# One read of x into four 48-lane buffers, with the odd/even split on ScalarE

## The chip, the cores and the metric

One core of one Trainium2 chip runs the whole program. Times are device microseconds (us) of that core; less is better. Several executions of the kernel before are shown, and one more was profiled; spans and positions in time count from the start of the profiled execution.

## What is computed

The input `x` is (4, 48, 128, 128) float32: four images, 48 channels. Four residual layers follow one another, each of the form `x = x + layer(group_norm(x))` with 16 groups of channels. Only the start of the first one matters here:

```
x = x + L0(gn(x))        # 1x1 conv to q,k,v; 3x3 depthwise conv; channel attention; 1x1 projection
x = x + L1(gn(x)); x = x + L2(gn(x))      # scans over rows and over columns, 5-tap convolutions
x = x + L3(gn(x))        # gelu twice, layer norm, depthwise and pointwise gates, projection
```

The group norm of an image needs the mean and variance over the image, so nothing of L0 can be computed for an image before all of it has been read.

## The kernel before

The five engines run programs of their own, ordered by hand with semaphores. Lanes are SBUF partitions. `LO` is lanes 0 to 47 and `HI` lanes 64 to 111; `image` keeps all four images on chip, even columns of a row on LO, odd columns on HI, so that 112 lanes work at once.

**Loading (L375 to L386, L632 to L640).** An image is read in 8 chunks of 16 rows (48 channels x 2048 elements, 384 KB); 32 chunks in all. There are two buffers `rows_in[0]` (in the tile `band`) and `rows_in[1]` (the end of the tile `work`). The sync engine's queue (SP) issues two transfers for a chunk: all columns to LO (L383), and the same rows again, begun one element later, to HI (L385). ScalarE (ACT) then takes every second element of both lane groups in one copy of 112 x 1024 into `image` (L637, `split`) and increments `s_split`; SP may refill the buffer from then on. Two memsets on GpSimd (POOL, L524) zero the lanes 48 to 63 of the buffers first, and SP waits for both (L376).

**Norm of image 0.** VectorE (DVE) first builds weights: `qk_w` and `qk_w2` (L1182, L1186), and 18 products for `v_taps` (L1189), from which the output weights of an image come later; all this waits for POOL to have zeroed those tiles (`s_zero`). Then `x_stats` takes the statistics of each chunk of image 0 (L1133, two instructions), behind its split. `group_norm` (L1143 to L1166) goes back and forth between DVE, TensorE (PE) and ACT. Then ACT normalises the first block of 8 double rows (`stage`, L665), and PE can begin.

**First product phase (`query_keys`, L886 to L929, with 32 pairs).** PE does per pair 24 matmuls of L904 (`conv_pair`) and, for the pair before, 8 of L919 (`gram_pair`). DVE copies each pair out of PSUM (`take_pair`, L1208); `gram_pair(i-1)` needs that copy. The images 1 to 3 are read during this phase: in each of 8 blocks (4 pairs) ACT does one `stage` and then three splits (L683 to L688). From block 2 on `stage(0, n)` waits until the pairs of block n-2 are done. DVE has the statistics of one chunk behind every `take_pair` from 1 to 24 (L1271 to L1274): at `take_pair` i it waits for split 8 + i - 1, and `take_pair` i+1 is queued behind that wait. At pair 29 the norm of images 1 to 3 follows.

After the last chunk SP issues 22 loads of gate constants and 72 of scan weights, used much later. The output weights are first needed in `tap_weights(0)` (L941), in the second product phase.

Of the kernel before, what the change touches and what calls it, by code (L numbers as in the profile page):

```python
# [13 lines left out]
ALU = mybir.AluOpType  # L14
# [3 lines left out]
ds = bass.ds  # L18

NB, C, H, W = 4, 48, 128, 128  # L20
HALF = 64
P = HALF + C
LO, HI = slice(0, C), slice(HALF, P)
K2, J2 = H // 2, W // 2
# [9 lines left out]
IN_COLS = IN_ROWS * W  # L34
LOADS = H // IN_ROWS

BLK = 8
# [3 lines left out]
QK = 2 * C  # L41
# [19 lines left out]


TWO = 2

ONE = C

# [6 lines left out]
WORK = 13488  # L73
# [30 lines left out]
def build(nc, x, qkv_t, v_w, dw_t, dw_v, proj_t, temp, scan_w, scan_b,  # L104
          w1, b1, gamma, beta, gdw, gdw_b, gpw_t, gpw_b, w2, b2,
          ident_c, group_half_c, group_flat_c, saved, flat, out):
    with ExitStack() as ctx:
# [3 lines left out]
        def sem(name):  # L111
            return ctx.enter_context(nc.semaphore(name))
# [17 lines left out]
        band = sb("band", [128, 3 * G, 128])  # L130
# [5 lines left out]
        image_l = image[0:P, :].rearrange("p (g s k j b) -> p g s k j b", g=2, s=2, k=K2, b=2)  # L136
        image_n = image[0:P, :].rearrange("p (g n b) -> p g b n", g=2, b=2)

        def cut(at, dims, parts=128):
            n = 1  # L140
            for m in dims:
                n *= m
            v = work[0:parts, at:at + n]
            if len(dims) == 2:
                v = v.rearrange("p (a b) -> p a b", a=dims[0])
            elif len(dims) == 3:
                v = v.rearrange("p (a b c) -> p a b c", a=dims[0], b=dims[1])
            return v


        rows_in = [band[0:P, :, :].rearrange("p a b -> p (a b)")[:, 0:IN_COLS], cut(WORK - IN_COLS, [IN_COLS], P)]
        blk_z = [cut(i * 2 * ZSUB, [2 * ZSUB], P) for i in range(2)]
        blk_n = [cut((2 + i) * 2 * ZSUB, [2 * ZSUB], P) for i in range(2)]

# [2 lines left out]
        at = 8 * ZSUB  # L157
        qkv_sb = cut(at, [3 * C], P)
# [3 lines left out]
        qk_w2 = cut(at, [2, QK], P)  # L162
        at += 2 * QK
        v_taps = cut(at, [9, P], C)
# [5 lines left out]
        dw_sb = cut(at, [9, 3 * C], P)  # L170
# [4 lines left out]
        v_sb, proj_sb, logits, probs, probs_n, mix_t = (cut(at + i * C, [C], C) for i in range(6))  # L175
        ones = cut(at + 6 * C, [C], QK)
        at += 7 * C
        dwv_sb, temp_sb, col = cut(at, [9], C), cut(at + 9, [1], C), cut(at + 10, [8], QK)
# [8 lines left out]
        at = WORK - KEPT * CHUNK  # L187
# [8 lines left out]
        at = 1024 + G * GW  # L196
# [7 lines left out]
        at = WORK - KEPT * CHUNK  # L204
# [27 lines left out]
        s_gap = sem("s_gap")  # L232
        s_zero = sem("s_zero")
        s_border = sem("s_border")
        s_load = [sem(f"s_load{i}") for i in range(2)]
        s_split = sem("s_split")
        s_stat = sem("s_stat")
        s_dve = sem("s_dve")
# [4 lines left out]
        s_wts = sem("s_wts")  # L243
# [3 lines left out]
        s_qk_sb = sem("s_qk_sb")  # L247
        s_gram = sem("s_gram")
# [5 lines left out]
        s_x1 = sem("s_x1")  # L254
# [118 lines left out]
        def _(sp):  # L373

            rows = x.rearrange("b c h w -> b c (h w)")  # L375
            sp.wait_ge(s_gap, 2)  # L376
            with sp.Fori(0, NB) as b:
                with sp.Fori(0, LOADS // 2) as q:
                    for m in range(2):

                        sp.wait_ge(s_split, b * LOADS + q * 2 + m + 1)
                        src = rows[ds(b, 1), :, ds(q * 2 * IN_COLS + m * IN_COLS, IN_COLS)]
                        sp.dma_start(rows_in[m][LO, :], src.rearrange("b c n -> (b c) n")).then_inc(s_load[m], 16)  # L383
                        src = rows[ds(b, 1), :, ds(q * 2 * IN_COLS + m * IN_COLS + 1, IN_COLS - 1)]
                        sp.dma_start(rows_in[m][HI, 0:IN_COLS - 1],  # L385
                                     src.rearrange("b c n -> (b c) n")).then_inc(s_load[m], 16)  # L386
            gate_consts = [(gdw_sb, gdw.partition_broadcast(128)), (gam_sb, gamma.partition_broadcast(128)),
                           (bet_sb, beta.partition_broadcast(128)), (dwb_sb, gdw_b.partition_broadcast(128)),
# [29 lines left out]
            for i in range(SAVES):  # L418
                sp.wait_ge(s_x1, TWO + (NB - 1) * 2 * NBLK + (i + 1) * 2 * NBLK // SAVES)
                for half, rows in enumerate((LO, HI)):  # L420
                    dst, src = (v.rearrange("p (s n) -> p s n", s=2)[:, :, i * IMG // SAVES:(i + 1) * IMG // SAVES]
                                for v in (saved[0][half, :, 2 * IMG:], image[rows, 2 * IMG:]))
# [90 lines left out]
        def _(pool):  # L513
# [3 lines left out]
                pool_chain.link(nc.gpsimd.memset(v, value))  # L517


            for s, n in ((s_split, TWO), (s_qk_sb, TWO), (s_gram, TWO), (s_x1, TWO),  # L520
                         (s_conv, 2 * NBLK), (s_qk, 4), (s_swap, 1), (s_add, TWO)):
                pool.sem_inc(s, n)
            for m in range(2):
                nc.gpsimd.memset(rows_in[m][32:HALF, :], 0.0).then_inc(s_gap, 1)  # L524
            pool.wait_ge(s_gap, 2)
            for m in range(2):
                ms(blk_n[m], 0.0)
# [23 lines left out]
            n = 0  # L551
# [22 lines left out]
            for t in range(1, 2 * NBLK, 2):  # L574
                pool.wait_ge(s_back[t % GAP], 32 * (t // GAP + 1))
                dst = piece(image if t < HELD else back[t % GAP], t)
# [12 lines left out]
            n = N_BAND + 1  # L589
# [31 lines left out]
        def _(act):  # L621
# [9 lines left out]

            def split(c):  # L632

                m, b, k0 = c % 2, c // LOADS, c % LOADS * BLK
                act.wait_ge(s_load[m], 32 * (c // 2 + 1))
                src = rows_in[m].rearrange("p (k s j q) -> p s k j q", k=BLK, s=2, j=J2)[:, :, :, :, 0]
                nc.scalar.copy(image_l[:, b // 2, :, k0:k0 + BLK, :, b % 2], src).then_inc(s_split, 1)  # L637

            for c in range(LOADS):
                split(c)  # L640
# [231 lines left out]
        def _(pe):  # L872
# [67 lines left out]

            def tap_weights(b):  # L941

                pe.wait_ge(s_sm_v, 5 * b + 5)
                for t in range(9):
                    last = mm(bank_wt[0:P, t * C:(t + 1) * C], v_taps[:, t, :], mix_t, start=True, stop=True)
                last.then_inc(s_sm_t, 1)
# [177 lines left out]
        def _(dve):  # L1124
            chain = Chain(dve, s_dve)
            link = chain.link
            v = nc.vector
# [7 lines left out]
            def group_norm(r, parts, n_stat, c0=0, c1=NB, which=(0, 1, 2)):  # L1135


                with_ones, to_tokens = 2 <= r < 6, r >= 6
                p, c = slice(0, parts), slice(c0, c1)
                q = slice(0, 128) if to_tokens else p  # L1140
                if 0 in which:
                    for b in range(c0, c1):
                        last = v.bn_aggr(mean_var[p, b, :], stat6[p, b, 0:6 * n_stat])  # L1143
                    last.then_inc(s_gn_v, 1)
                if 1 in which:
                    dve.wait_ge(s_gn_mm, 2 * r + 1)
                    link(v.tensor_copy(gn_mean[p, c], bank_gn[p, c]))

                    link(v.tensor_tensor(gn_off[p, c], mean_var[p, c, 0], gn_mean[p, c], ALU.subtract))
                    link(v.tensor_tensor(gn_sq[p, c], gn_off[p, c], gn_off[p, c], ALU.mult))  # L1150
                    v.tensor_tensor(gn_sq[p, c], gn_sq[p, c], mean_var[p, c, 1], ALU.add).then_inc(s_gn_v, 1)
                if 2 in which:
                    dve.wait_ge(s_gn_mm, 2 * r + 2)
                    v.tensor_scalar(gn_var[q, c], bank_gn[q, NB + c0:NB + c1], GN_EPS, None, ALU.add).then_inc(s_gn_v, 1)  # L1154
                    dve.wait_ge(s_gn_std, r + 1)
                    link(v.reciprocal(gn_scale[q, c], gn_std[q, c]))
                    if to_tokens:
                        v.scalar_tensor_tensor(out=gn_shift[:, c], in0=bank_gn[:, 2 * NB + c0:2 * NB + c1], scalar=-1.0,
                                               in1=gn_scale[:, c], op0=ALU.mult, op1=ALU.mult).then_inc(s_gn, 1)
                    elif with_ones:  # L1160
                        link(v.tensor_scalar(gn_scale[p, c], gn_scale[p, c], live_row[:, :], None, ALU.mult))
                        link(v.scalar_tensor_tensor(out=gn_shift[p, c], in0=gn_mean[p, c], scalar=-1.0,
                                                    in1=gn_scale[p, c], op0=ALU.mult, op1=ALU.mult))
                        v.tensor_scalar(gn_shift[p, c], gn_shift[p, c], one_row, None, ALU.add).then_inc(s_gn, 1)
                    else:
                        v.scalar_tensor_tensor(out=gn_shift[p, c], in0=gn_mean[p, c], scalar=-1.0, in1=gn_scale[p, c],  # L1166
                                               op0=ALU.mult, op1=ALU.mult).then_inc(s_gn, 1)
                    dve.wait_ge(s_gn, r + 1)
# [14 lines left out]
                                    ALU.mult)  # L1183
            for side, dx in ((0, 0), (1, 2)):
                for dy, rows in enumerate((LO, HI)):
                    v.tensor_tensor(qk_w2[rows, side, :], qkv_sb[rows, 0:QK], dw_sb[rows, dy * 3 + dx, 0:QK], ALU.mult)  # L1186
            for t in range(9):
                for cols in (LO, HI):
                    last = v.tensor_scalar(v_taps[:, t, cols], v_sb, dwv_sb[:, t:t + 1], None, ALU.mult)  # L1189
            last.then_inc(s_wts, 1)  # L1190
            def x_stats(c):

                dve.wait_ge(s_split, c + 1 + TWO)
                for s in range(2):
                    at = s * SUB + c % LOADS * BN
                    b = c // LOADS
                    last = take_stats(P, b, c % LOADS * 2 + s, image_n[:, b // 2, b % 2, at:at + BN])
                last.then_inc(s_stat, 1)
# [2 lines left out]
                x_stats(c)  # L1201
            dve.wait_ge(s_stat, 1 + LOADS)
            group_norm(0, P, NSTAT, 0, 1)

            def take_pair(pairs, i):
                dve.wait_ge(s_qk, pairs + (i + 1 + 4))
# [123 lines left out]
            for layer in range(2):  # L1330
                if layer:
# [7 lines left out]
                    for t in range(0, 2 * NBLK, 2):  # L1339
# [5 lines left out]
                        last = sums(t)  # L1345
# [191 lines left out]
```

## Time and profile before

| | us |
|---|---|
| median of 3 runs | 2691.73 |
| the runs | 2691.76, 2686.31, 2691.73 |
| profiled execution | 2685.25 |
| its span | 2683.4 |
| PE busy | 2388.4 (89%) |
| DVE busy | 1330.0 (50%) |
| ACT busy | 798.8 (30%) |
| POOL busy | 211.3 (8%) |

The profiled execution is 1.85 us longer than its span. A busy share is a mean over all stages; the change touches the first 215 us alone.

### The profile page before, as it was taken

What the parts mean: (1) busy time and instruction counts of PE and PEld (TensorE: products, weight loads), DVE (VectorE), ACT (ScalarE), POOL (GpSimd) and SP (SyncE); (2) the same over time, 40 slices, a digit from 0 to 9 for tenths busy, and PEclk for the clock granted to TensorE, in tenths of its full rate; (3) what the DMA queues carried; (4) which work ended last, traced back from release to release, by engine and by line L of the source; (5) the groups of instructions that cost most, each with busy time, mean ns of one, the idle gap of its engine ahead of it and who ended that gap; (6) DMA issues with size and microseconds to landing.
All of it is one profiled execution on the core that took longest, in us unless ns stands there. A gap on an engine that the chain in (4) does not pass through costs nothing.

```text
span 2683.4 us, 45712 instructions
## 1 busy us (share of the span) xinstructions
PE 2388.4 (89%) x18588; PEld 2129.1 (79%) x18588; DVE 1330.0 (50%) x3212; ACT 798.8 (30%) x1240; POOL 211.3 (8%) x260
## 2 busy tenths in 40 slices
PE   1999999999999999999999991799999999943785
PEld 1999957956963499999999991799999999942453
DVE  3323344345346544444555558544444555567855
ACT  3533354344245530244002443300441000002441
POOL 2000000000000181000000006300000000000321
PEclk9999999999999999999999996899999999976898
DMA  8840000004000440000000007500000000049734
GB/s 151 154 86 8 1 1 1 1 1 90 6 1 0 94 72 1 1 1 1 1 1 1 1 1 239 126 1 1 1 1 1 1 1 1 1 129 278 240 110 125
DMA packets 80040, 129.89 MB, mean 48 GB/s; under 512 B 10577, under 2 KB 59953, under 8 KB 76945
## 3 DMA queue, kind: packets, MB, share of 16 engines
q1 hardware_dynamic: 72544, 123.36, 19.2%
q10 hardware_dynamic: 7184, 3.84, 0.6%
q8 instruction: 145, 2.38, 0.4%
q14 instruction: 39, 0.31, 0.0%
q0 software_dynamic: 128, 0.01, 0.0%
HBM read 76.85 MB, written 50.33 MB: 47 GB/s over the span
## 4 chain that ended last, share of the span: by engine, by line
PE 82%; DVE 9%; ACT 3%; DMA 2%; SPq 1%; issue 1%; POOL 0%; ACTq 0%; DVEq 0%; POOLq 0%
PE bank L1003 18%; PE bank L1004 16%; PE bank L1005 16%; PE bank L904 14%; PE bank L966 6%; PE bank L919 3%; PE bank L909 3%; DVE stats L1133 3%; ACT work L665 3%; PE bank L1111 2%; DMA work<-in_x 1%; SPq L355 1%; PE bank L1082 1%; DVE band L1252 1%; DVE image L1342 1%
## 5 line engine op out<-in xcount | busy, mean ns | idle before, releaser
L1328 DVE TENSOR_TENSOR image<-bank,image 112x128 f32<-112x128 f32 x2032 | 660.5, 325 | 712.6 <-PE bank L1005 712.6
L1003 PE MATMUL bank<-image,scan_wt 112*112 112x128 f32 x4064 | 810.5, 280 | 9.8 <-ACT image L762 6.7
L1004 PE MATMUL bank<-image,scan_wt 112*112 112x126 f32 x4064 | 771.7, 271 | 0.0
L1005 PE MATMUL bank<-image,scan_wt 112*112 112x126 f32 x4064 | 770.7, 270 | 0.0
L1004 PEld LDWEIGHTS bank<-image,scan_wt 112*112 112x112 f32 x4064 | 581.9, 176 | 0.0
L1005 PEld LDWEIGHTS bank<-image,scan_wt 112*112 112x112 f32 x4064 | 579.4, 176 | 0.0
L1003 PEld LDWEIGHTS bank<-image,scan_wt 112*112 112x112 f32 x4064 | 567.2, 175 | 15.3 <-ACT image L762 7.1
L665 ACT ACTIVATE work<-image,gn_shift,gn_scale 48x567 f32<-48x567 f32 (+5 forms) x384 | 334.9, 905 | 329.4 <-PE bank L909 220.4
L904 PE MATMUL bank<-work 112*128 112x192 f32 x2304 | 422.9, 332 | 10.5 <-issue 10.5
L904 PEld LDWEIGHTS bank<-work 112*128 112x128 f32 x2304 | 374.0, 192 | 12.9 <-issue 12.5
L758 ACT COPY work<-image 48x256 f32 x192 | 80.4, 419 | 686.0 <-PE bank L1005 685.6
L966 PE MATMUL bank<-work 112*48 112x512 f32 x1152 | 260.2, 598 | 10.8 <-DVE image L1264 7.1
L1208 DVE COPY work<-bank 128x384 f32<-128x384 f32 x128 | 71.3, 557 | 347.9 <-PE bank L909 265.9
L966 PEld LDWEIGHTS bank<-work 112*48 112x48 f32 x1152 | 83.5, 124 | 174.1 <-issue 169.9
L1133 DVE BATCH_NORM_STATS2 stats<-image 112x6 f32<-112x512 f32 x228 | 145.6, 682 | 44.6 <-ACT image L637 42.3
L644 ACT ACTIVATE gn_std<-gn_var 128x2 f32<-128x2 f32 (+2 forms) x8 | 1.6, 204 | 496.1 <-DVE gn_var L1154 496.1
L919 PE MATMUL bank<-work 128*96 128x96 f32 x1024 | 108.6, 248 | 3.8 <-DVE work L1208 3.8
L879 PE MATMUL bank<-mean_var,group_half 112*112 112x2 f32 (+2 forms) x12 | 2.6, 283 | 120.2 <-DVE mean_var L1143 120.2
L919 PEld LDWEIGHTS bank<-work 128*96 128x96 f32 x1024 | 99.9, 165 | 4.6 <-DVE work L1208 4.1
L879 PEld LDWEIGHTS bank<-mean_var,group_half 112*112 112x112 f32 x12 | 2.2, 230 | 122.2 <-DVE mean_var L1143 73.2
L760 ACT COPY image<-image x192 | 84.4, 440 | 32.4 <-ACT work L758 32.3
L762 ACT COPY image<-work 48x256 f32 x192 | 78.9, 411 | 16.4
(154 smaller groups left out, 1498.8 us busy)
## 6 DMA issues: line engine op xcount, KB each, us to landing
work<-saved SPq DMA_DIRECT2D x64, 384.0 KB, 9.3
image<-flat_rows SPq DMA_DIRECT2D x4, 3072.0 KB, 18.5
out<-image SPq DMA_DIRECT2D x8, 1536.0 KB, 7.3
flat_rows<-image SPq DMA_DIRECT2D x46, 192.0 KB, 6.5
saved<-image SPq DMA_DIRECT2D x20, 384.0 KB, 8.1
band<-in_x SPq DMA_DIRECT2D x16, 384.0 KB, 5.6
work<-in_x SPq DMA_DIRECT2D x16, 384.0 KB, 5.8
saved<-image SPq DMA_DIRECT2D x8, 768.0 KB, 8.1
```

The source lines that it names most:

```text
L665: last = nc.scalar.activation(dst.rearrange("p (k j) -> p k j", j=J2)[:, :, d[0]:d[1]], src, ACT.Identity, bias=gn_shift[part, b:b + 1], s ...
L758: nc.scalar.copy(swap_tmp[HI], part(LO, 1)).then_inc(s_swap, 1)
L760: nc.scalar.copy(part(LO, 1), part(HI, 0)).then_inc(s_swap, 1)
L904: last = mm(dst, (blk_z, blk_n)[buf][n % 2][:, o:o + 2 * J2], qk_w[buf][:, dy].rearrange("p a b -> p (a b)"), start=(t == 0), stop=(packed ...
L909: last = mm(dst[:, side * QK:(side + 1) * QK], blk_2[n % 2][:, side, sub, o:o + 2 * J2], qk_w2[:, side, :], start=False, stop=(side == 1))
L919: last = mm(bank_gram[0:QK, 0:QK], v, v, start=(i == 0 and c == 0), stop=(i == PAIRS - 1 and c == 3))
L966: last = mm(bank_out[sub][cols, :], weights, data, start=(t < 2), stop=(t >= len(prods) - 2))
L1003: mm(dst, wt[:, 1], src, start=True, stop=False)
L1004: mm(dst[:, 1:J2, :], wt[:, 0], src[:, 0:J2 - 1, :], start=False, stop=False)
L1005: mm(dst[:, 0:J2 - 1, :], wt[:, 2], src[:, 1:J2, :], start=False, stop=True).then_inc(s_prod[g], 1)
L1133: return v.bn_stats(dst, src)
L1328: v.tensor_tensor(line(g, along_w, at), prod, line(g, along_w, src), ALU.add).then_inc(s_state[g], 1)
```

## The change

Each chunk is read once. Four half buffers are used: LO of the first tile, LO of the second, HI of the first, HI of the second, in this order; the buffer of chunk c is c mod 4, and SP issues one transfer for a chunk, with up to four chunks in flight. ACT's `split` now makes two copies of 1024 elements: odd columns to HI (48 lanes), then even columns to lanes 0 to 63 (64 lanes), both from the same lane group. Two more memsets zero the lanes 112 to 127 (and 96 to 111 ahead of their load) of the two tiles; SP waits for all four. The 18 products of `v_taps` move from ahead of the statistics of image 0 to behind its group norm, and `tap_weights` waits for them.

```diff
+        in_bufs = [band[:, :, :].rearrange("p a b -> p (a b)")[:, 0:IN_COLS], cut(WORK - IN_COLS, [IN_COLS])]
+        rows_in = [b[0:P, :] for b in in_bufs]
...
-                with sp.Fori(0, LOADS // 2) as q:
-                    for m in range(2):
-                        sp.wait_ge(s_split, b * LOADS + q * 2 + m + 1)
-                        src = rows[ds(b, 1), :, ds(q * 2 * IN_COLS + m * IN_COLS, IN_COLS)]
-                        sp.dma_start(rows_in[m][LO, :], src.rearrange("b c n -> (b c) n")).then_inc(s_load[m], 16)
-                        src = rows[ds(b, 1), :, ds(q * 2 * IN_COLS + m * IN_COLS + 1, IN_COLS - 1)]
-                        sp.dma_start(rows_in[m][HI, 0:IN_COLS - 1],
+                with sp.Fori(0, LOADS // FOUR) as q:
+                    for m in range(FOUR):
+                        sp.wait_ge(s_split, b * LOADS + q * FOUR + m + 1)
+                        src = rows[ds(b, 1), :, ds(q * FOUR * IN_COLS + m * IN_COLS, IN_COLS)]
+                        sp.dma_start(in_bufs[m % 2][(LO, HI)[m // 2], :],
                                      src.rearrange("b c n -> (b c) n")).then_inc(s_load[m], 16)
...
             for m in range(2):
-                nc.gpsimd.memset(rows_in[m][32:HALF, :], 0.0).then_inc(s_gap, 1)
+                nc.gpsimd.memset(in_bufs[m][32:HALF, :], 0.0)
+                nc.gpsimd.memset(in_bufs[m][96:128, :], 0.0).then_inc(s_gap, 1)
...
             def split(c):
-                m, b, k0 = c % 2, c // LOADS, c % LOADS * BLK
-                act.wait_ge(s_load[m], 32 * (c // 2 + 1))
-                src = rows_in[m].rearrange("p (k s j q) -> p s k j q", k=BLK, s=2, j=J2)[:, :, :, :, 0]
-                nc.scalar.copy(image_l[:, b // 2, :, k0:k0 + BLK, :, b % 2], src).then_inc(s_split, 1)
+                m, b, k0 = c % FOUR, c // LOADS, c % LOADS * BLK
+                act.wait_ge(s_load[m], 16 * (c // FOUR + 1))
+                for q, lanes, dst in ((1, C, HI), (0, HALF, slice(0, HALF))):
+                    at = m // 2 * HALF
+                    src = in_bufs[m % 2][at:at + lanes, :].rearrange("p (k s j q) -> p s k j q", k=BLK, s=2, j=J2)
+                    last = nc.scalar.copy(image_l[dst, b // 2, :, k0:k0 + BLK, :, b % 2], src[:, :, :, :, q])
+                last.then_inc(s_split, 1)
...
             def tap_weights(b):
+                if not isinstance(b, int) or b == 0:
+                    pe.wait_ge(s_wts, 2)
...
-            for t in range(9):
-                for cols in (LO, HI):
-                    last = v.tensor_scalar(v_taps[:, t, cols], v_sb, dwv_sb[:, t:t + 1], None, ALU.mult)
             last.then_inc(s_wts, 1)
             def x_stats(c):
-                dve.wait_ge(s_split, c + 1 + TWO)
+                dve.wait_ge(s_split, c + 1 + FOUR)
...
             group_norm(0, P, NSTAT, 0, 1)
+            for t in range(9):
+                for cols in (LO, HI):
+                    last = v.tensor_scalar(v_taps[:, t, cols], v_sb, dwv_sb[:, t:t + 1], None, ALU.mult)
+            last.then_inc(s_wts, 1)
```

## Rows read from the trace of the kernel before

**Rows 1.** The page: busy tenths in 40 slices of 67 us.

```profile
PE   1999999999999999999999991799999999943785
DMA  8840000004000440000000007500000000049734
```

**Rows 2.** The timeline of the start: start us, duration us, engine, line, what [idle before].

```profile
3.13 1.80 POOL L524 MEMSET work<- 32x2048 f32 x1
5.56 0.43 SPq L383 DMA_DIRECT2D band<-in_x  x1
13.94 3.44 DVE L1182 TENSOR_TENSOR work<-work 48x96 f32<-48x96 f32 x18 [4.04 <-POOL work L538]
...
18.46 2.86 DVE L1189 TENSOR_SCALAR work<-work 48x48 f32<-48x48 f32 x18
...
45.03 1.09 ACT L637 COPY image<-work 112x1024 f32<-112x1024 f32 x1 [3.72 <-DMA work<-in_x]
46.15 1.29 DVE L1133 BATCH_NORM_STATS2 stats<-image 112x6 f32<-112x512 f32 x2 [3.52 <-ACT image L637]
50.94 2.58 ACT L665 ACTIVATE work<-image,gn_shift,gn_scale 112x576 f32<-112x576 f32 x3 [0.43 <-DVE gn_shift L1166]
56.34 10.06 PE L904 MATMUL bank<-work 112*128 112x192 f32 x48 [6.26 <-issue]
62.59 0.56 DVE L1208 COPY work<-bank 128x384 f32<-128x384 f32 x1 [11.69 <-PE bank L904]
```

**Rows 3.** Windows: busy us of each engine, granted clock, DMA share, GB/s.

```profile
15.00:45.00 30.00, 0.00 (x0) 0.00 (x0) 14.92 (x49) 6.64 (x6) 0.74 (x1) 1.00 0.99 171
```

**Rows 4.** DMA issues at 57.6 to 59.3 us: KB each, us to landing.

```profile
band<-in_x SPq DMA_DIRECT2D x1, 384.0 KB, 4.7
work<-in_x SPq DMA_DIRECT2D x1, 384.0 KB, 8.2
band<-in_x SPq DMA_DIRECT2D x1, 383.8 KB, 6.4
work<-in_x SPq DMA_DIRECT2D x1, 383.8 KB, 10.0
```

**Rows 5.** A small transfer of the start, from the whole trace's DMA issues.

```profile
group_half<-in_group_half_c ACTq DMA_DIRECT2D x1, 49.0 KB, 1.9
```

**Rows 6.** ACT's groups by form, 0 to 230 us: busy us, mean ns.

```profile
L665 ACT ACTIVATE work<-image,gn_shift,gn_scale 48x567 f32<-48x567 f32 x34 | 30.7, 904 | 0.2
L665 ACT ACTIVATE work<-image,gn_shift,gn_scale 112x576 f32<-112x576 f32 x17 | 15.6, 916 | 10.8 <-PE bank L904 9.8 <-DVE gn_shift L1166 0.9
```

**Rows 7.** The timeline of blocks 5 to 7 of the first product phase.

```profile
137.43 1.29 DVE L1133 BATCH_NORM_STATS2 stats<-image 112x6 f32<-112x512 f32 x2 [1.32 <-ACT image L637]
...
153.79 0.84 PE L919 MATMUL bank<-work 128*96 128x96 f32 x8
154.71 1.13 ACT L637 COPY image<-band 112x1024 f32<-112x1024 f32 x1
155.74 1.16 ACT L637 COPY image<-work 112x1024 f32<-112x1024 f32 x1
155.87 1.29 DVE L1133 BATCH_NORM_STATS2 stats<-image 112x6 f32<-112x512 f32 x2 [5.93 <-ACT image L637]
157.07 0.54 DVE L1208 COPY work<-bank 128x384 f32<-128x384 f32 x1
158.40 0.84 PE L919 MATMUL bank<-work 128*96 128x96 f32 x8
...
174.35 1.29 DVE L1133 BATCH_NORM_STATS2 stats<-image 112x6 f32<-112x512 f32 x2 [8.43 <-ACT image L637]
176.15 1.31 PE L919 MATMUL bank<-work 128*96 128x96 f32 x8 [3.76 <-DVE work L1208]
```

**Rows 8.** Windows around the stall at 172 us, columns as in rows 3.

```profile
176.10:181.00 4.90, 4.85 (x23) 4.86 (x24) 1.64 (x3) 0.00 (x0) 0.00 (x0) 0.65 0.87 147
181.00:211.00 30.00, 29.16 (x204) 29.07 (x203) 7.07 (x18) 3.74 (x5) 0.00 (x0) 1.00 0.10 13
```

More of the change, by code:

```diff
@@ L63 @@
 TWO = 2
+FOUR = 4
 ONE = C
@@ L148, in cut @@
             return v
-        rows_in = [band[0:P, :, :].rearrange("p a b -> p (a b)")[:, 0:IN_COLS], cut(WORK - IN_COLS, [IN_COLS], P)]
+        in_bufs = [band[:, :, :].rearrange("p a b -> p (a b)")[:, 0:IN_COLS], cut(WORK - IN_COLS, [IN_COLS])]
+        rows_in = [b[0:P, :] for b in in_bufs]
         blk_z = [cut(i * 2 * ZSUB, [2 * ZSUB], P) for i in range(2)]
@@ L234, in build @@
         s_border = sem("s_border")
-        s_load = [sem(f"s_load{i}") for i in range(2)]
+        s_load = [sem(f"s_load{i}") for i in range(FOUR)]
         s_split = sem("s_split")
@@ L517, in ms @@
                 pool_chain.link(nc.gpsimd.memset(v, value))
-            for s, n in ((s_split, TWO), (s_qk_sb, TWO), (s_gram, TWO), (s_x1, TWO),
+            for s, n in ((s_split, FOUR), (s_qk_sb, TWO), (s_gram, TWO), (s_x1, TWO),
                          (s_conv, 2 * NBLK), (s_qk, 4), (s_swap, 1), (s_add, TWO)):
@@ L1185, in _ @@
                 for dy, rows in enumerate((LO, HI)):
-                    v.tensor_tensor(qk_w2[rows, side, :], qkv_sb[rows, 0:QK], dw_sb[rows, dy * 3 + dx, 0:QK], ALU.mult)
-            for t in range(9):
-                for cols in (LO, HI):
-                    last = v.tensor_scalar(v_taps[:, t, cols], v_sb, dwv_sb[:, t:t + 1], None, ALU.mult)
+                    last = v.tensor_tensor(qk_w2[rows, side, :], qkv_sb[rows, 0:QK], dw_sb[rows, dy * 3 + dx, 0:QK], ALU.mult)
             last.then_inc(s_wts, 1)
             def x_stats(c):
-                dve.wait_ge(s_split, c + 1 + TWO)
+                dve.wait_ge(s_split, c + 1 + FOUR)
                 for s in range(2):
```

## The prediction

> **What bounds the kernel now.** I read the page's slices first. The reader is to see that PE is busy nearly everywhere but not in the first slice, where the transfers are [rows 1]; the change touches the loading, so the question is how much of the time ahead of PE's first product belongs to it, and whether PE stays fed afterwards.
>
> The timeline of the start answers the first half [rows 2]. PE's first product starts at 56.34 us. Backwards: the first `stage` starts at 50.94, the norm's exchange before it runs from the end of the last statistics (46.15 + 1.29 = 47.44), those wait for the split at 45.03, and that waits for its transfer. From 15 to 45 us the DMA engines are 0.99 busy at 171 GB/s, while ACT is busy 6.64 of 30 us [rows 3]. So the start is bound by the bytes of x, and each chunk is moved twice: 786 KB (2 x 384 KB) at 171 GB/s is 4.6 us.
>
> The second half is in the timeline of blocks 5 to 7 [rows 7]: PE runs without a gap until block 7, where `gram_pair(23)` starts at 176.15 after an idle of 3.76 us, released by DVE's copy. That copy was queued behind statistics which waited 8.43 us for ACT. So here ACT's chain, stage then split, is already late once, and the change lengthens exactly that chain.
>
> **Part by part.**
>
> *Memsets, and SP behind them.* Two more memsets of 32x2048 at 1.8 us each; one follows the other after 1.75 us, so SP's first issue moves from 5.56 to 5.56 + 3.5 = 9.06 us, and POOL's zeroing with everything behind it by the same 3.5 us [rows 2]. This is on the path and is paid. DVE's other weights (22 instructions, from 13.94 to 18.46, 4.5 us) then run from 17.45 to 21.95.
>
> *One read per chunk.* How far apart do transfers of one lane group land? Four were issued into an empty queue at 57.6, 58.2, 58.8 and 59.3 us; with 4.7, 6.4, 8.2 and 10.0 us to landing they land at 62.3, 64.6, 67.0 and 69.3 [rows 4]. They are served one after the other, 2.3 us each, LO and HI alike, which is also 393 kB at 171 GB/s [rows 3]. So I take 4.7 us for the first and 2.3 for each further one: chunk 0 lands at 9.06 + 4.7 = 13.8, chunk 7 at 13.8 + 7 x 2.3 = 29.9. The queue does not run dry: a buffer is filled again after split (2.15 us) plus issue (0.2) plus landing (4.7), some 7 us, and four chunks in service take 9.2. Bounds: below, the transfers cost less than ACT's splits and something else binds (next paragraph but one); above, 2.8 us each, from the 4.7 of the first one less the 1.9 that a 49 KB transfer takes [rows 5].
>
> *Two copies per split.* A second copy costs what the first does: 48 lanes x 567 take 904 ns and 112 x 576 take 916 [rows 6], so lanes do not matter and elements do. Two splits in a row start 1.03 us apart (154.71, 155.74) [rows 7], so a split takes 1.03 + 1.12 = 2.15 us. This just keeps pace with 2.3 us per chunk. The Trainium skill, "ScalarE: Activation LUTs", section "What ACT_TABLE_LOAD costs", has one element per cycle and lane, 186 ns + 0.833 ns per element and an overlap of 93 ns back to back. By that rule the split by lanes is pure loss for ACT; as an estimate two copies take 2 x 1039 - 93 = 1985 ns, and the net gain reckoned below would be 0.4 us more. The trace agrees on the rule and is 5 to 12% above it in the copy's duration (1.09 to 1.16 us).
>
> *The end of the load.* The last split ends at 29.9 + 2.15 = 32.0, its statistics (1.29) at 33.3 instead of 47.44: a gain of **14.1 us**. DVE is in time: seven chunks of statistics from 21.95 take 9.0 us, to 31.0. If transfers were no limit at all, DVE with eight chunks would end at 21.95 + 10.3 = 32.2, a gain of 15.2: that is the upper bound. At 2.8 us per chunk the end is 36.9 and the gain 10.6. The norm's exchange, the first stage and PE's start follow as before, so PE starts near 42.2.
>
> *`v_taps` behind the norm.* 18 products, 2.86 us, move off the stretch ahead of the statistics, where DVE had slack anyway. In their new place DVE is idle for 11.69 us before its first `take_pair` [rows 2]. Cost nothing; were that cover gone, 2.86 us. The added wait on PE in `tap_weights` is met some 200 us early.
>
> *The product phase.* Per block ACT has some 5.4 us of stage (50.94 to 56.34 [rows 2]) and three splits, 3 x 2.1 = 6.3 us, 11.7 us in all; PE needs four pairs of 4.6 (153.79 to 158.40 [rows 7]), 18.4 us. So ACT does not fall behind for good, and the stage still starts when PE's pairs release it. But the first split of a block ends 1.03 us later after that release, its statistics and the queued `take_pair` with it. In block 7 this adds 1.03 us to the 3.76 us idle. In block 6 the copy of pair 20 ends at 157.07 + 0.54 = 157.61 and is needed at 158.40 [rows 7]: slack 0.79, of which some 0.06 is signalling; the delay of 1.03 leaves a new stall of 0.3 us. In block 5 the statistics that wait for ACT start at 137.43; 1.03 later they end at 139.75, the copy behind them (pair 17) would be done by 140.3, and it is needed only three pairs ahead of 158.40, at 144.6; the blocks before are clearer still. The second and third split of a block are late by 2 and 3 us too, but DVE, one chunk per pair of 4.6 us, then has the time. Sum: **1.3 us lost**. Bound above: all three splits of blocks 6 and 7 exposed, 6 x 1.03 = 6.2 us.
>
> *SP's tail.* The last x transfers are issued earlier, by the extra buffers and the shorter queue, and the 94 small loads behind them too; nothing waits for these before the scans.
>
> **Sum.** 14.1 - 1.3 = 12.8 us. Against the profiled execution, 2685.25 - 12.8 = 2672.5; against the median, 2691.73 - 12.8 = 2678.9. The runs shown lie at both levels, 5.4 us (0.2%) apart, which is also about what a measurement of this kernel can tell from no change. I predict 2678, toward the median's level.
>
> **Rivals.**
>
> *Transfers cease to be the limit* (more gain). For it: LO alone may go faster without the shifted second read. Against: LO and HI land at the same spacing [rows 4]. Gain 15.2 - 1.3 = 13.9: 2671 to 2678.
>
> *ACT's second copy costs PE more.* For it: the chain is already late in block 7, and `take_pair` sits behind the wait. Against: the slack of the earlier blocks. With 6.2 us lost the gain is 7.9: 2677 to 2684; within the noise only where a further block stalls.
>
> *One lane group is slower alone.* The other side. The Trainium skill, "SBUF — State Buffer", section "Door 1: The DMA port swizzle", says that lanes 0 to 63 reach only 8 of the 16 ports, as do 64 to 127, so transfers of one group share half the ports. Its figure, 27.2 GB/s a port, gives an estimate of 1.8 us for 393 kB, under the 2.3 measured. As a mechanism of this kernel: LO and HI of a chunk were served side by side, and now two LO chunks follow each other. At 2.8 us each the net gain is 10.6 - 1.3 = 9.3 us (2676 to 2682). Were they wholly side by side, each would take 4.6, chunk 7 would land at 46.0, and the end would be 49.4 + 1.3 against 47.4: 3.3 us slower (2688.5 to 2695). It decides from 7s = 47.4 - 1.3 - 13.8 - 3.4, s = 4.1 us. Against it: side by side, LO and HI would land together, and they land 2.3 us apart [rows 4].
>
> *The clock stays down.* After the 3.76 us stall the granted clock is 0.65 for 4.9 us and then 1.00 for the rest [rows 8]. A longer stall (4.8 us) might leave it at the lower level, 1.2 instead of 2.4 GHz, for the rest of the phase: 30 us of PE work doubled, 17 us slower in the net. It decides from 26 us at the lower level. Against it: the first product comes after an idle of 50 us, and its first 48 matmuls take 10.06 us where two whole pairs, L919 included, later take 9.2 [rows 2, 7].
>
> **How the numbers follow.** Forecast 0.68 (net gain 11 to 13.9). Transfers no limit 0.09. ACT costs PE more 0.12, of which 0.03 within 0.2%. Lane group 0.07: 0.04 faster, 0.02 within, 0.01 slower. Clock 0.04: 0.01 within, 0.03 slower. So faster 0.90, within 0.06, slower 0.04. The range runs from the largest gain at the lower level (2685.25 - 15.2 = 2670, less 1) to some 6 us below the median, 2686, which holds the milder rivals.
>
> **What would show it.** First x transfer issued near 9.1 us; landings 2.3 us apart; last split of image 0 ending near 32, statistics near 33.3, first `stage` near 36.8, first product near 42.2. Copies of 48x1024 and 64x1024 at 1.1 us each. 22 DVE instructions ahead of the statistics, 18 behind the norm, inside DVE's idle. Stalls of PE ahead of L919: near 4.8 us in block 7, 0.3 in block 6, none elsewhere, and everything from about 215 us on shifted by a constant 12 to 13 us. It is wrong if landings are spaced by over 2.8 us, if stalls show in blocks 1 to 5, or if the granted clock stays below 1.00 after block 7.

## The result and the profile after

| | us |
|---|---|
| before, median of 7 runs | 2689.79 (2686.31 to 2691.76) |
| changed, median of 7 runs | 2679.25 (2674.84 to 2681.64) |
| ratio, 95% interval | 0.9958 (0.9948 to 0.9968) |
| changed, profiled execution and its span | 2674.84, 2673.0 |

The kernel is 10.5 us faster; 12.8 was forecast. The predicted 2678 is 1.25 us from the median, closer than the gain was, since the median of the kernel before fell by 1.9 us (from 2691.73) with the further runs. The span fell by 10.4 us. Lines of the changed kernel lie some lines lower: the split is L641, the load L386, the statistics L1140, `conv_pair` L909, `gram_pair` L924, `take_pair` L1216, `v_taps` L1210.

The timeline of the start answers [rows 2]; the columns are start, duration, engine, line, what, and idle time before it with its releaser.

```profile
6.91 1.80 POOL L526 MEMSET work<- 32x2048 f32 x1
9.35 0.43 SPq L386 DMA_DIRECT2D band<-in_x  x1
14.63 2.24 ACT L641 COPY image<-band 48x1024 f32<-48x1024 f32 x2 [7.86 <-DMA band<-in_x]
16.90 2.24 ACT L641 COPY image<-work 48x1024 f32<-48x1024 f32 x2
17.74 3.44 DVE L1189 TENSOR_TENSOR work<-work 48x96 f32<-48x96 f32 x18 [8.95 <-POOL work L540]
...
31.19 2.22 ACT L641 COPY image<-work 48x1024 f32<-48x1024 f32 x2
33.45 1.29 DVE L1140 BATCH_NORM_STATS2 stats<-image 112x6 f32<-112x512 f32 x2 [1.05 <-ACT image L641]
...
38.23 2.86 DVE L1210 TENSOR_SCALAR work<-work 48x48 f32<-48x48 f32 x18
38.24 2.59 ACT L670 ACTIVATE work<-image,gn_shift,gn_scale 112x576 f32<-112x576 f32 x3 [0.43 <-DVE gn_shift L1173]
...
43.65 9.76 PE L909 MATMUL bank<-work 112*128 112x192 f32 x48 [6.27 <-issue]
...
49.55 0.56 DVE L1216 COPY work<-bank 128x384 f32<-128x384 f32 x1 [8.45 <-PE bank L909]
```

The first load starts 3.79 us later than before, the last statistics 12.70 us earlier, and PE's first product 12.69 us earlier (43.65 for 56.34). `v_taps` stands beside the first `stage`, and DVE is still idle for 8.45 us behind it: its place costs nothing.

The DMA issues of the first four chunks and a stretch of the load (windows; the columns as in rows 3) answer [rows 3, 4].

```profile
band<-in_x SPq DMA_DIRECT2D x1, 384.0 KB, 5.3
work<-in_x SPq DMA_DIRECT2D x1, 384.0 KB, 6.7
band<-in_x SPq DMA_DIRECT2D x1, 384.0 KB, 8.6
work<-in_x SPq DMA_DIRECT2D x1, 384.0 KB, 10.4
```

```profile
15.00:33.00 18.00, 0.00 (x0) 0.00 (x0) 13.01 (x36) 16.99 (x16) 4.20 (x7) 1.00 1.02 173
```

Issued at 9.35, 10.10, 10.72 and 11.33 us, they land at 14.65, 16.8, 19.3 and 21.7: 2.35 us apart. The DMA engines are as full as before and move the same 173 GB/s, of which every byte is now used; ACT is busy 16.99 of 18 us and only just keeps up.

The timeline of blocks 6 and 7 answers [rows 7].

```profile
140.81 0.84 PE L924 MATMUL bank<-work 128*96 128x96 f32 x8
...
145.65 0.92 PE L924 MATMUL bank<-work 128*96 128x96 f32 x8
...
160.54 2.19 ACT L641 COPY image<-work 48x1024 f32<-48x1024 f32 x2
162.76 1.29 DVE L1140 BATCH_NORM_STATS2 stats<-image 112x6 f32<-112x512 f32 x2 [11.67 <-ACT image L641]
163.96 0.54 DVE L1216 COPY work<-bank 128x384 f32<-128x384 f32 x1
164.56 1.59 PE L924 MATMUL bank<-work 128*96 128x96 f32 x8 [4.85 <-DVE work L1216]
165.95 6.11 PE L909 MATMUL bank<-work 112*128 112x192 f32 x24
171.89 0.84 PE L924 MATMUL bank<-work 128*96 128x96 f32 x8
```

```profile
164.50:170.00 5.50, 5.44 (x21) 5.44 (x22) 3.04 (x6) 2.72 (x3) 0.00 (x0) 0.50 0.10 10
170.00:195.60 25.60, 25.60 (x181) 25.60 (x180) 4.18 (x8) 0.00 (x0) 0.00 (x0) 1.00 0.13 20
```

In block 7 PE waits 4.85 us for DVE's copy, 1.09 us more than before. In block 6 the gram products come 4.84 us behind those of the pair before, in place of 4.61. Behind the longer stall the clock is at its lower level (0.50 of 2.4 GHz) for the 5.5 us of the first of the two windows, and the next pair needs 7.33 us from gram to gram (164.56 to 171.89). In the kernel before, the clock was 0.65 over 4.9 us [rows 8], and the pair behind the stall needed 6.34 us, from 176.15 to this line:

```profile
182.49 0.84 PE L919 MATMUL bank<-work 128*96 128x96 f32 x8
```

The second norm's mean starts at 195.6 us where it was 206.2: 10.6 us are kept, and 10.4 at the end of the span.

### The profile page after: what moved, and what is told of

Its sections match the earlier page's. It is cut to its first block, busy times and chain, and to the rows that moved or that the text cites. A ratio compares the mean times of both kernels' runs of the same rounds, so it can differ in the third digit from the quotient of the medians.

```text
span 2673.0 us, 45635 instructions
## 1 busy us (share of the span) xinstructions
PE 2386.1 (89%) x18588; PEld 2126.8 (80%) x18588; DVE 1332.0 (50%) x3212; ACT 836.5 (31%) x1272; POOL 214.9 (8%) x262
## 3 DMA queue, kind: packets, MB, share of 16 engines
q1 hardware_dynamic: 70496, 110.78, 16.8%
## 4 chain that ended last, share of the span: by engine, by line
PE 82%; DVE 9%; ACT 4%; DMA 2%; issue 1%; SPq 1%; POOL 0%; ACTq 0%; DVEq 0%; POOLq 0%
PE bank L1010 18%; PE bank L1011 16%; PE bank L1012 16%; PE bank L909 14%; PE bank L973 7%; PE bank L924 3%; PE bank L914 3%; ACT work L670 3%; DVE stats L1140 2%; PE bank L1118 2%; PE bank L1089 1%; DMA image<-flat_rows 1%; DVE image L1350 1%; SPq L358 1%; DVE band L1260 1%
## 5 line engine op out<-in xcount | busy, mean ns | idle before, releaser
L909 PE MATMUL bank<-work 112*128 112x192 f32 x2304 | 423.3, 332 | 10.5 <-issue 10.5
L909 PEld LDWEIGHTS bank<-work 112*128 112x128 f32 x2304 | 374.4, 192 | 12.9 <-issue 12.4
L973 PE MATMUL bank<-work 112*48 112x512 f32 x1152 | 260.3, 598 | 10.5 <-DVE image L1272 6.8
L1216 DVE COPY work<-bank 128x384 f32<-128x384 f32 x128 | 71.4, 558 | 349.8 <-PE bank L914 265.8
L1140 DVE BATCH_NORM_STATS2 stats<-image 112x6 f32<-112x512 f32 x228 | 145.4, 684 | 27.9 <-ACT image L641 25.6
L924 PE MATMUL bank<-work 128*96 128x96 f32 x1024 | 109.0, 249 | 4.9 <-DVE work L1216 4.8
L924 PEld LDWEIGHTS bank<-work 128*96 128x96 f32 x1024 | 100.1, 165 | 6.0 <-DVE work L1216 5.5
```

The costliest lines, as they stand in the source:

```text
L909: last = mm(dst, (blk_z, blk_n)[buf][n % 2][:, o:o + 2 * J2], qk_w[buf][:, dy].rearrange("p a b -> p (a b)"), start=(t == 0), stop=(packed ...
L924: last = mm(bank_gram[0:QK, 0:QK], v, v, start=(i == 0 and c == 0), stop=(i == PAIRS - 1 and c == 3))
L973: last = mm(bank_out[sub][cols, :], weights, data, start=(t < 2), stop=(t >= len(prods) - 2))
L1140: return v.bn_stats(dst, src)
```

## The experiments

Seven more kernels ran, two of them a second time, and the changed kernel once more. Since the stages behind the second norm are the same program in all of them and vary by some us between executions, single executions are read by two marks, PE's first product and the second norm's first matrix product:

| kernel | first product | second norm | median or single time |
|---|---|---|---|
| before | 56.34 | 206.2 | 2689.8 |
| changed | 43.65 | 195.6 | 2679.2 |
| before, two copies | 58.17 | 210.9 | 2693.8 (single) |
| changed, `v_taps` ahead | 43.89 | 196.4 | 2674.7 (single) |
| changed, image 0 moved twice | 64.08 | 217.0 | 2707.0 (single) |
| changed, two buffers | 51.24 | 204.6 | 2698.8 (single), 2687.9 (again) |
| changed, two memsets on DVE | 40.35 | 192.5 | 2677.2 (single) |
| changed, four splits per block | 44.72 | 188.9 | 2670.7 |
| both | 40.52 | 185.5 | 2668.5, 2666.8 (again) |

**Image 0 moved twice.** The bytes of the kernel before, in the buffers of the changed one:

```diff
+                sp.dma_start(in_bufs[m % 2][lanes, :], src).then_inc(s_load[m], 16)
+                sp.dma_start(image[lanes, 2 * IMG + c * IN_COLS:2 * IMG + (c + 1) * IN_COLS], src).then_inc(s_load[m], 16)
```

> The changed kernel, with each of image 0's eight chunks moved twice, as in the kernel before, the second time into columns of the image tile that are written over later; buffers, their order and the splits as in the changed kernel. Theory (the gain at the start is the bytes of x): landings 4.7 us apart, the last near 50 us, first product near 62, 18 to 19 us later than in the changed kernel. Rival (the gain is the number of transfers in flight, and the engines of the transfers had room): first product within 2 us of 43.65.

The splits of the first and the last chunk, and a window of the load:

```profile
16.60 2.26 ACT L648 COPY image<-band 48x1024 f32<-48x1024 f32 x2 [9.85 <-DMA image<-in_x]
...
51.67 2.18 ACT L648 COPY image<-work 48x1024 f32<-48x1024 f32 x2 [2.42 <-DMA image<-in_x]
```

```profile
10.00:50.00 40.00, 0.00 (x0) 0.00 (x0) 12.86 (x36) 15.40 (x14) 8.84 (x13) 1.00 1.02 156
```

Chunks come 5.0 us apart ((51.67 - 16.60) / 7), at a DMA share of 1.02, and the first product is 20.4 us late. Theory right, rival out: with four buffers but twice the bytes (and, as in the kernel before, twice the transfers) the start is slower than in the kernel before.

**Two buffers.** `FOUR` is 2: x is read once, into LO of the two tiles.

```diff
-FOUR = 4
+FOUR = 2
```

> The changed kernel with two buffers (both on LO) in place of four, x still read once. Theory (both are needed: half the bytes, and enough chunks in flight to cover a landing of 5 us and a split of 2.3): a buffer comes round every 7.7 us, so 3.8 us a chunk in place of 2.35; chunk 7 lands near 40, first product near 52 to 53, 9 us later; still ahead of the 56.34 of the kernel before. Rival (the bytes alone): first product within 1 us of 43.65.

Three splits and a window:

```profile
22.41 2.23 ACT L641 COPY image<-band 48x1024 f32<-48x1024 f32 x2 [3.12 <-DMA band<-in_x]
24.67 2.20 ACT L641 COPY image<-work 48x1024 f32<-48x1024 f32 x2
...
29.39 2.19 ACT L641 COPY image<-band 48x1024 f32<-48x1024 f32 x2 [2.52 <-DMA band<-in_x]
```

```profile
10.00:30.00 20.00, 0.00 (x0) 0.00 (x0) 9.40 (x30) 9.50 (x9) 8.84 (x13) 1.00 0.65 118
```

A buffer comes round in 7.0 us, 3.5 us a chunk, and the DMA engines are 0.65 busy: 7.6 of the 12.7 us are lost again (9 were expected). Half the bytes pay in full only with enough chunks in flight. In all, though, this execution took 9 us more than the kernel before, while its first phase was 1.6 us shorter. So it ran again:

> The kernel with two buffers once more, since its one look had a first phase 1.6 us shorter than in the kernel before (206.2 to 204.6 us up to the second norm) and yet took 9 us more in all. Theory (the later stages, whose program is the same, vary by some us between executions, above all around the exchange with memory near 1660 to 1700 us): median within 4 us of the kernel before's, ratio between 0.998 and 1.001. Rival (two buffers on the lower lanes make a later stage slower, too): again 2696 us or more, ratio 1.003 or above, with the stretch between the norms at 1660 and 1700 us at 39 to 40 us in place of 34 to 35.

Median 2687.89 us, ratio 0.9993 (0.9981 to 1.0005): no difference from the kernel before that the runs can tell, as the marks have it (a second norm at 205.2 us this time and 204.6 the first, for 206.2). The stretch between ACT's two square roots at 1662.0 and 1696.3 took 34.3 us this time, and 39.8 in the first execution. The rival is out. Of the 10.4 us between the spans of the two executions (2697.0 and 2686.6) 5.5 lie in this stretch; what caused them stays open.

**Two copies in the kernel before.** The split's one copy of 112 lanes becomes one of 48 and one of 64; nothing else changes.

```diff
+                for lanes in (HI, slice(0, HALF)):
+                    src = rows_in[m][lanes].rearrange("p (k s j q) -> p s k j q", k=BLK, s=2, j=J2)[:, :, :, :, 0]
+                    last = nc.scalar.copy(image_l[lanes, b // 2, :, k0:k0 + BLK, :, b % 2], src)
+                last.then_inc(s_split, 1)
```

> The kernel before, with the split done as two copies (HI's 48 lanes, then 64 lanes) in place of one over 112; loads, memsets and weights as before. Theory (a copy's price goes by its elements and not by its lanes, and only shows where ACT is waited for): each copy 1.1 us; the last split of image 0 ends 1.1 us later, so the first product near 57.4 instead of 56.34; new stall of 0.3 us in block 6 and 4.8 instead of 3.8 in block 7, and slower pairs behind it by 1.1 us: some 3.5 us at the end of the phase. Rival (the second copy is hidden by the waits for transfers): first product at 56.3 to 56.5 and the stall in block 7 at 3.8 us.

A split of ACT in block 5, and the stalls from PE's timeline of blocks 6 and 7:

```profile
150.64 2.28 ACT L638 COPY image<-work 48x1024 f32<-48x1024 f32 x2 [5.03 <-DMA work<-in_x]
...
162.07 0.92 PE L921 MATMUL bank<-work 128*96 128x96 f32 x8 [1.90 <-DVE work L1210]
...
180.84 1.22 PE L921 MATMUL bank<-work 128*96 128x96 f32 x8 [4.66 <-DVE work L1210]
```

It costs 4.7 us at the second norm; 3.5 were expected. The first product is 1.8 us late and not 1.1, and block 6 waits 1.9 us and not 0.3: with two buffers a later split also means a later load for the chunk after the next, which had been left out of the sum. The split at 150.64 had waited 5.03 us for its transfer, and the stage of block 6, queued behind it on ACT, began at 152.82; in the kernel before, ACT was free from 145.8 and that stage waited for PE alone, until 149.38. In block 7 the wait is 4.66, as expected, but the pair behind it took 6.35 us, as after the shorter stall (6.34); the 1.1 us more that were expected there did not come. So two copies alone make the first phase slower; the changed kernel takes a smaller loss in its product phase out of a larger gain. The single time, 2693.8, lies within the spread of the kernel before on that chip (2686.05 to 2697.79) and decides nothing by itself.

**`v_taps` back ahead of the statistics.**

```diff
+            for t in range(9):
+                for cols in (LO, HI):
+                    last = v.tensor_scalar(v_taps[:, t, cols], v_sb, dwv_sb[:, t:t + 1], None, ALU.mult)
             last.then_inc(s_wts, 1)
             def x_stats(c):
```

> The changed kernel with the 18 products of v_taps put back ahead of image 0's statistics. Theory (with the shorter load DVE has hardly any slack left there): statistics begin at 25.1 instead of 22.3, eight chunks of 1.28 us end near 35.4 instead of 34.7, first product near 44.3, 0.6 to 0.7 us later. Rival (the slack that DVE had before is still there): first product at 43.6 to 43.8.

```profile
25.02 8.39 DVE L1138 BATCH_NORM_STATS2 stats<-image 112x6 f32<-112x512 f32 x14
...
33.71 1.28 DVE L1138 BATCH_NORM_STATS2 stats<-image 112x6 f32<-112x512 f32 x2 [0.30 <-ACT image L641]
```

The first product is 0.24 us later than in the changed kernel, less than the 0.6 expected and just over the rival's 43.8. DVE took seven chunks in 8.39 us and still waited 0.30 for ACT, where it waits 1.05 in the changed kernel. DVE's slack ahead of the last chunk is nearly used up, but it covers the 18 products. Moving them was worth nothing that can be measured here: identical starts differ by more (43.65, 44.22 and 44.72 us for the first product in three executions).

**Two of the memsets on DVE.** POOL keeps the first tile's two.

```diff
-            for m in range(2):
-                nc.gpsimd.memset(in_bufs[m][32:HALF, :], 0.0)
-                nc.gpsimd.memset(in_bufs[m][96:128, :], 0.0).then_inc(s_gap, 1)
+            nc.gpsimd.memset(in_bufs[0][32:HALF, :], 0.0)
+            nc.gpsimd.memset(in_bufs[0][96:128, :], 0.0).then_inc(s_gap, 1)
...
+            v.memset(in_bufs[1][32:HALF, :], 0.0)
+            v.memset(in_bufs[1][96:128, :], 0.0).then_inc(s_gap, 1)
             v.memset(bank_out[0][:, :], 0.0)
```

> The changed kernel with two of the four memsets ahead of the loads on DVE, splits three per block as there. Theory: first load near 5.7 us, first product near 39.5 to 40.3 us, and the stalls of blocks 6 and 7 as in the changed kernel (0.3 and 4.8 us): the gain of the start is carried to the end of the phase, 3.4 to 4.2 us. Rival (the constants' loads or ACT take the place): first product within 1 us of 43.65.

The first load is issued at 5.88 us, the first product starts at 40.35 (3.3 us earlier), the stall of block 7 stays at 4.8 us, and 3.1 us are left at the second norm, a little under the 3.4 to 4.2 expected. The two added memsets are on the path, as the forecast had them.

**Four splits in blocks 0 to 5.** The statistics of a pair then find their chunk ready in every block.

```diff
-                for c in range(3):
-                    split(LOADS + 3 * n + c)
+                for c in range(4 if n < 6 else 0):
+                    split(LOADS + 4 * n + c)
```

> The changed kernel with four splits in each of blocks 0 to 5 and none in blocks 6 and 7, in place of three in each of eight; nothing else. Theory (PE is held up in blocks 6 and 7 because DVE's statistics there wait for a split that comes behind the stage): no wait of PE for DVE's copy ahead of the gram products in any block, no drop of the granted clock behind it; the first product stays near 43.7 us, and against the changed kernel 4.85 + 0.3 us of stall and 2.8 us of slow pairs behind it go, some 7.5 us (2665 us in the profile's own span, ratio to the kernel before near 0.993). Rival (ACT is loaded to its limit, four splits of 2.27 us and a stage of 5.3 in a block of 18.4 us): stage 1 to 5 come late, PE waits for stages in blocks 1 to 5, and the gain is under 3 us.

All waits of PE from 45 to 190 us (who waited for whom: total, times, longest), and one window over the phase:

```profile
PE bank L909 <- issue: 6.3, 1, 6.3
PE bank L884 <- DVE gn_sq L1158: 0.8, 1, 0.8
```

```profile
44.70:188.80 144.10, 144.08 (x984) 144.10 (x985) 46.77 (x81) 90.95 (x92) 0.00 (x0) 1.00 0.35 60
```

The 6.3 us end where the phase begins. No wait for DVE's copy is left; the 32 pairs take 144.1 us without a gap at a granted clock of 1.00, against the changed kernel:

```profile
43.65:195.60 151.95, 147.03 (x984) 146.44 (x985) 47.11 (x81) 90.42 (x92) 0.00 (x0) 0.98 0.31 57
```

So late splits cost the changed kernel 7.9 us in this execution: 4.9 idle (151.95 - 147.03) and 2.9 in slower products (147.03 - 144.08). The runs repeated below, of the changed kernel and of the one with both edits, have phases of 152.1 and 144.7 us, 7.4 apart. The span is 2668.3 us where 2665 was expected, with a first product 1.1 us later (44.72). Median 2670.66 us, ratio 0.9934 (0.9922 to 0.9947). The rival, ACT at its limit in blocks 1 to 5, is out.

**Both together.**

> As the run before, and two of the four memsets ahead of the loads moved from POOL to DVE, which is idle then. Theory (SP's first load and POOL's zeroing, with DVE's weights behind it, are each 3.7 us late by the two added memsets, and all of that is on the path): first load issued near 5.7 us instead of 9.35, first product near 39.5 to 40.3 instead of 43.65, some 11 us off the changed kernel in all, ratio to the kernel before near 0.9915. Rival (DMA with the constants' loads, or ACT, takes the place): first load earlier, but the first product within 1 us of 43.65.

Median 2668.46 us over 6 runs from 2664.08 to 2679.52, ratio 0.9934 (0.9917 to 0.9951): by that interval no better than the four splits alone, though its second norm is 3.4 us earlier. It ran again, beside the changed kernel:

> Four splits per block and two memsets on DVE once more, on one chip with the changed kernel itself. Theory: 10 to 11 us less than the changed kernel, ratio to the kernel before 0.991 to 0.993. Rival (its later stages lose again what the start gains): within 4 us of the changed kernel.

> The changed kernel itself, for comparison on the same chip: ratio to the kernel before 0.995 to 0.997; first product near 43.7 us, stalls of 0.3 and 4.8 us in blocks 6 and 7.

Both together: 2666.75 us, ratio 0.9916 (0.9899 to 0.9932). The changed kernel: 2678.17 us, ratio 0.9956 (0.9940 to 0.9972), first product at 44.22, one wait of 4.8 us. That is 11.4 us less than the changed kernel and 22.1 less than before; it beats both.

## Why the prediction was right, and where its sum was off

*Bound by the bytes of x.* Right, and shown by moving image 0 twice.

*Memsets on the path.* Right. They cost 3.79 us at the first load, not 3.5: four follow each other after 1.84 us, not 1.75.

*The spacing of transfers.* 2.35 us measured, 2.3 taken; the first chunk landed 5.3 us after its issue, 4.7 taken. Chunks in the same lane group are as fast as alternating ones. The rival that LO and HI had been served side by side is out. The rival that transfers cease to be the limit is out, too: the DMA share is 1.02, and ACT still waits for transfers within the load (0.22 us ahead of the split at 19.36). The Trainium skill, "SBUF — State Buffer", section "Can I just issue two DMAs to hit both halves?", says that such transfers serialize; the trace agrees, 2.3 us apart before and 2.35 now. The Trainium skill, "SBUF — State Buffer", section "Door 1: The DMA port swizzle", has 196 GB/s measured for lanes 0 to 63 at 1 MiB; here, with 48 lanes and 384 KB a transfer, it was 173.

*Two copies per split.* The copies of 48 and 64 lanes take 1.11 to 1.12 us each, as forecast, but they do not overlap within a split: 2.24 us, where 2.15 was taken from two splits that started 1.03 us apart. The Trainium skill, "ScalarE: Activation LUTs", section "What ACT_TABLE_LOAD costs", states an overlap of some 93 ns back to back; inside these splits the trace does not show it (21.71, then 22.83 us).

*The gain at the start*, 14.1 us in the sum, was **12.7**: 0.3 from the memsets, 0.6 from the first landing, 0.45 from the spacing (2.37 us from the first split to the last, (31.19 - 14.63) / 7) and 0.1 from the split make up the 1.4.

*`v_taps` costs nothing.* Right; and left where it was, it would have cost nothing measurable either.

*Blocks 6 and 7.* The place, the cause and the size of the stalls were right: 0.2 in block 6 (0.3 forecast), 4.85 in block 7 (4.8), none elsewhere. Against the kernel before they are 1.3 us more, as forecast. Yet the phase lost 2.1 us (151.95 against 149.88). The sum had put nothing down for how fast PE's products run: the pair behind the stall took 7.33 us and not 6.34, another **1.0 us**, and the first 48 products took 9.76 us and not 10.06, 0.3 less. The slower pair cannot be laid to the longer stall, for the changed kernel run again has the same stall and a faster pair, though its phase took much the same time in all (152.1 us):

```profile
44.22 10.95 PE L909 MATMUL bank<-work 112*128 112x192 f32 x48 [6.27 <-issue]
...
166.32 1.60 PE L924 MATMUL bank<-work 128*96 128x96 f32 x8 [4.84 <-DVE work L1216]
167.71 5.03 PE L909 MATMUL bank<-work 112*128 112x192 f32 x24
172.57 0.84 PE L924 MATMUL bank<-work 128*96 128x96 f32 x8
```

```profile
166.30:171.80 5.50, 5.48 (x28) 5.49 (x29) 3.03 (x5) 2.69 (x3) 0.00 (x0) 0.70 0.09 10
```

Here the pair behind the stall took 6.25 us (166.32 to 172.57), no more than in the kernel before, and the first 48 products 10.95. The forecast had the clock as a rival that would hold it down for the rest of the phase. That did not happen; it came back after one slow pair in both executions. The rival in which ACT's second copy costs PE 6.2 us is out as well.

*Sum.* 12.7 - 2.1 = 10.6, as the second norm shows, in place of 12.8; that is below the 11 to 13.9 of the main forecast and above what the rivals with less gain had (9.3 and 7.9). Mechanism right; two terms mis-sized, the start by 1.4 us and the product phase by 0.8. That 2678 came so near is in part luck: a gain 2.3 us too large met a median of the kernel before that came out 1.9 us lower.

## What to carry to other kernels

When a change halves the bytes of a stage that fills the DMA engines, count what is in flight as well: with two buffers most of this gain was lost, and with twice the bytes all of it. When it pays with work on an engine that another one waits for in program order, look for the few places where that engine is late already. Here two blocks of eight cost 7.4 to 7.9 us, and moving the same work some blocks earlier gave them back.

## What the hardware showed that was not expected

A stall costs PE more than the wait, and the surplus differs between executions. Where 4.61 us is usual from gram to gram, the pair behind an idle time of 3.76 us took 6.34 us, and behind 4.66 us 6.35. Behind 4.83 to 4.87 us it took 6.25 to 6.34 us in three executions and 7.33 to 7.79 in four; the changed kernel is in both groups, with a granted clock of 0.70 and of 0.50 over the 5.5 us from the stall's end. Behind the 1.90 us of the run with two copies in the kernel before it took 4.69 us (162.07 to 166.76), and the granted clock stayed at 1.00. Without the stall the phase had a granted clock of 1.00 throughout.

ACT's two copies of a split start 1.12 us apart without overlap, while copies of two splits in the kernel before started 1.03 us apart. The cause stays open.
